# Gate block: two intermediates moved to PSUM, and the second gate eviction moved ahead of the squares

### Which function is being tuned?

```python
# layer 0, on group-normalised x (16 x 128 x 128, 64 complex channels)
fg    = sigmoid(x @ Wf + bf + 2)
inp   = softplus(x @ Wd + bd) * 0.1 * sigmoid(x @ Wi + bi) * (B_f * x)      # complex product with B_f
def step(h_r, h_i):                      # 16 times from zero
    return (fg_r * (Ar*h_r - Ai*h_i) + inp_r,
            fg_i * (Ar*h_i + Ai*h_r) + inp_i)
x = x + h
```

### What does the change do?

`nT` and `T2` are written to the two banks of `pD` instead of SBUF; `pD` then becomes free for the next delta after `e4`, not after `gg`. ScalarE's order becomes `gate(u+2, 0)`, `gate(u+2, 1)`, then the four first squares of unit u+1.

```diff
@@ tensor
                 if u + 1 < UNITS:
-                    pe.wait_ge(g_done, u + 1)
+                    pe.wait_ge(v_done, vn(u, "e4"))
                     delta(u + 1)
@@ scalar, later_squares
-                square("TT", pZ[:, 0, :], t("nT"))
+                square("TT", pZ[:, 0, :], pD[:, 0, :])
-                square("sT", pZ[:, 1, :], t("nT"), scale=-1.0, bias=s["half"][:, :])
+                square("sT", pZ[:, 1, :], pD[:, 0, :], scale=-1.0, bias=s["half"][:, :])
-                square("sq", pZ[:, 0, :], t("T2"), bias=s["half"][:, :])
+                square("sq", pZ[:, 0, :], pD[:, 1, :], bias=s["half"][:, :])
@@ scalar, order
                 if u + 2 < UNITS:
                     gate(u + 2, 0)
+                if u + 2 < UNITS:
+                    gate(u + 2, 1)
                 if u + 1 < UNITS:
                     first_squares(u + 1)
-                if u + 2 < UNITS:
-                    gate(u + 2, 1)
@@ vector
-                step("nT", lambda: tsc(t("nT"), d, 2.0, K0, ALU.mult, ALU.subtract))
+                v.wait_ge(g_done, u + 1)
+                step("nT", lambda: tsc(pD[:, 0, :], d, 2.0, K0, ALU.mult, ALU.subtract))
...
-                v.wait_ge(g_done, u + 1)
                 step("v", lambda: tts(X, gg[:, :], X, ALU.mult))
...
-                step("T2", lambda: tsc(t("T2"), t("D"), -2.0, K0, ALU.mult, ALU.add))
+                step("T2", lambda: tsc(pD[:, 1, :], t("D"), -2.0, K0, ALU.mult, ALU.add))
...
-                step("c1N", lambda: tsc(t("c1N"), t("nT"), -1.0, t("D"), ALU.add, ALU.mult))
+                step("c1N", lambda: tsc(t("c1N"), pD[:, 0, :], -1.0, t("D"), ALU.add, ALU.mult))
...
-                step("e4", lambda: tsc(K1, t("T2"), 1.0, t("E"), ALU.add, ALU.mult))
+                step("e4", lambda: tsc(K1, pD[:, 1, :], 1.0, t("E"), ALU.add, ALU.mult))
@@ gpsimd
                 g.tensor_tensor(w2c(fa[par][:, :]), f, pair(tables[:, 0, :]), ALU.mult).then_inc(p_done, 1)
+                after(g, p_done, pn(u - 1, "d"))
                 g.tensor_tensor(half(t("p")), fr, fim, ALU.mult).then_inc(p_done, 1)
```

More of the change, by code:

```diff
@@ L537, in layer0 @@
         block = ctx.enter_context(nc.Block())
-        NAMES = "p nt0 nt1 d0 d1 nT D E T2 e4 c1M c2M c1N c2N pN1 pN2 alpha beta".split()
+        NAMES = "p nt0 nt1 d0 d1 D E e4 c1M c2M c1N c2N pN1 pN2 alpha beta".split()
         tmp = sb("tmp", [P, len(NAMES), HALF])
@@ L761, in _ @@
             gate(1, 0)
+            gate(1, 1)
             first_squares(0)
-            gate(1, 1)
             for u in range(UNITS):
```

### What does the profiler show before the change?

The page is one execution under the profiler, slowest core; times in us unless marked ns, Lnnn a source line. Parts: engine busy times, 40 slices in busy tenths (PEclk is TensorE's granted clock), DMA queues, the critical chain, the costliest instruction groups (busy, mean ns, idle before and its releaser), DMA issues. The chain is left out here.

```text
span 1263.2 us, 12830 instructions; the slowest of 8 cores (1230.9 to 1263.2 us)
## 1 busy us (share of the span) xinstructions
PE 944.7 (75%) x4424; PEld 647.3 (51%) x4424; DVE 937.9 (74%) x1166; ACT 855.5 (68%) x994; POOL 722.4 (57%) x451
## 2 busy tenths in 40 slices
PE   3856042988888788888888885256888799969995
PEld 2534032666566566666666664122433344449995
DVE  2668935999999999999999998034667758953332
ACT  1657842777787778777877783124767678878784
POOL 0255638578778777877787773023434445528544
PEclk9866556799999999999999998668989999989998
DMA  6788893335455364526445330499999997636767
GB/s 187 233 249 281 282 315 92 71 92 158 125 155 138 103 195 122 165 87 191 125 122 163 112 104 34 143 211 234 220 225 234 233 200 175 146 142 226 218 222 260
DMA packets 128367, 220.76 MB, mean 175 GB/s; under 512 B 4996, under 2 KB 98206, under 8 KB 120350
## 3 DMA queue, kind: packets, MB, share of 16 engines
q1 hardware_dynamic: 128302, 219.94, 63.5%
HBM read 147.83 MB, written 72.09 MB: 174 GB/s over the span
## 5 line engine op out<-in xcount | busy, mean ns | idle before, releaser
L1080 PE MATMUL pC<-xn,tp 112*128 112x512 f32 x512 | 237.5, 620 | 34.9 <-DMA tp<-in_taps 33.4
L1286 POOL TENSOR_SCALAR xn<-xg,rstd_x,nmr_x 112x1024 f32<-112x1024 f32 (+1 forms) x128 | 121.3, 967 | 213.4 <-DMA xg<-x 95.8
L1080 PEld LDWEIGHTS pC<-xn,tp 112*128 112x128 f32 x512 | 98.5, 197 | 163.2 <-issue 114.7
L886 POOL TENSOR_TENSOR fa<-fi,stage 128x1024 f32<-128x1024 f32 x32 | 75.5, 2360 | 150.8 <-ACT fi L714 133.7
L618 PE MATMUL pZ<-first,xnT 128*128 128x256 f32 x512 | 138.4, 395 | 0.0
L726 ACT ACTIVATE ot<-pZ 128x1024 f32<-128x1024 f32 x32 | 62.8, 1962 | 108.9 <-PE pZ L633 98.9
L1415 POOL TENSOR_TENSOR x1t<-x1t,b_o 128x512 f32<-128x512 f32 x64 | 80.5, 1294 | 72.9 <-DMA x1t<-x1n 72.9
L1386 ACT ACTIVATE hT<-dT,bias_o,scale_o 64x512 f32<-64x512 f32 x128 | 100.2, 783 | 30.6 <-PE dT L1359 28.8
L618 PEld LDWEIGHTS pZ<-first,xnT 128*128 128x128 f32 x512 | 102.0, 199 | 24.2 <-issue 2.8
L652 PE MATMUL pZ<-av,kept 128*128 128x512 f32 x128 | 71.6, 642 | 52.5 <-ACT fi L714 45.4
L1132 ACT ACTIVATE zt<-pC 64x512 f32<-64x512 f32 x128 | 75.7, 592 | 45.5 <-PE pC L1080 43.2
(11 more groups left out here) (154 smaller groups left out, 2462.8 us busy)
## 6 DMA issues: line engine op xcount, KB each, us to landing
xg<-x SPq DMA_DIRECT2D x32, 896.0 KB, 11.3
stage<-in_x SPq DMA_DIRECT2D x8, 2048.0 KB, 10.9
stage<-in_x SPq DMA_DIRECT2D x16, 1024.0 KB, 7.1
stage<-btabs SPq DMA_DIRECT2D x64, 256.0 KB, 8.2
x<-ot SPq DMA_DIRECT2D x8, 2048.0 KB
x1t<-x1n SPq DMA_DIRECT2D x16, 1024.0 KB, 7.0
out_y<-x1t SPq DMA_DIRECT2D x16, 1024.0 KB, 9.0
xs<-x SPq DMA_DIRECT2D x29, 512.0 KB, 9.4
```

Source lines behind the costliest of these rows:

```text
L886: g.tensor_tensor(w2c(fa[par][:, :]), f, pair(tables[:, 0, :]), ALU.mult).then_inc(p_done, 1)
L1080: last = pe.matmul(pC[c % NPS][:, :], tp[g % NTP][:, cc, dist, :], xn[g % 2][:, cc, :, :, dist:dist + K], start=dist == 0, stop=dist == 1)
L1286: p.tensor_scalar(view(dst[:, 0, 0, b, to:to + 1], [B * (K + 1), BLK], [BLK * B * (K + 1), CG], [1, k1 - k0]), src[:, :, b, :, k0:k1], rst ...
```

### How fast was the old version?

| what | before |
|---|---|
| median of 3 runs | 1268.93 us (1264.89 to 1271.1) |
| the profiled execution: its time | 1265.04 us |
| its span (slowest core, core 3) | 1263.2 us |
| spans of the other cores | 1230.9 to 1258.9 us |
| PE busy over the span | 944.7 us, 75% |
| DVE busy | 937.9 us, 74% |
| ACT busy | 855.5 us, 68% |
| POOL busy | 722.4 us, 57% |

### What happened to the run time?

New time over old: 1.0065, so slower.

| what | before | after |
|---|---|---|
| median of 20 runs each, taken together | 1258.31 us (1248.36 to 1290.54) | 1267.19 us (1254.64 to 1292.38) |
| ratio | 1 | 1.0065, 95% interval 1.0034 to 1.0097 |
| the profiled execution: its time | 1265.04 us | 1266.91 us |
| its span (slowest core) | 1263.2 us (core 3) | 1265.1 us (core 1) |
| first to last `nT`, median of the 8 cores | 570.6 us | 583.3 us |

The account below looks back on a forecast made before the run. The prediction took VectorE to bound the gate stage at 17.88 us per unit. Its terms, -1.03 + 0.45 + 0.6 = +0.02 us, times 32 came under 1 us, so it forecast 1268 us, range 1251 to 1276.

Parts of the forecast that it names:

- e4: VectorE operation on 512 values (L836) in the gate stage, not a run: forecast from 1.16 to about 0.69 us.
- In the gate stage VectorE sets the pace: Gate stage: one unit takes 17.88 us from `nT` to `nT`, and VectorE hardly idles.
- The saving of 1.03 us per unit: VectorE's `c1N` and `e4`: with one operand in PSUM both fall to about 0.69 us, saving 0.56 + 0.47 us.
- The cost of 0.45 us: Before `nT`: the second gate eviction, 1.00 us, delays `tt` by about 0.75 us and `nT` by about 0.45.
- The cost of 0.6 us: VectorE's `c1M`: GpSimd's `fa` starts about 2.5 us earlier, so `c1M` waits some 0.6 us for its end.
- The sum of these, +0.02 us per unit: Per unit of the gate stage: -1.03 + 0.45 + 0.6 us, times 32 under 1 us; within 0.5% had chance 0.54.
- The step that failed: TensorE's next delta: it now waits for `e4`, but TensorE is busy with the sums until then, costing nothing.
- The way to the other side that I named: Second half of gates late from TensorE: `tt` pushed 1.2 us instead of 0.75, +0.47 x 32; slower had chance 0.13.
- The 1284 us: Kernel time forecast for the slower case, gates late from TensorE, at +0.47 us in each of 32 units.

### Why was the prediction wrong?

The main cause of the measured slowdown is TensorE's clock. In the changed kernel TensorE idles 2.6 us in one piece before the gates of the next unit, and in 12 to 14 of 31 periods its clock then falls to half for about 3.4 us, just while it makes those gates, on which `nT` now waits. With one added wait that holds the sums back and so splits the idle time into 1.4 and 1.2 us, and nothing else, the low stretches vanish from mid-stage, the stage takes 562.1 instead of 583.3 us, and the kernel 1243.97 us. That is 21.2 us, or 1.6 us for each long period (core 1: 19.0 us over 12; core 0: 21.9 over 14), about what half a clock loses in 3.4 us. With the first half of delta computed twice, to fill part of the gap, the stage took 562.6 us and the kernel 1245.94.

Point by point:

- "In the gate stage VectorE sets the pace": true of the kernel before, where it idled 0.1 us before `nT` in a unit of 17.9 us. In the changed kernel, the gate path over TensorE and ScalarE sets the start of each unit, and `nT` waits 1.18 us for it on average.
- The saving of 1.03 us per unit by taking one operand of `c1N` and `e4` out of SBUF: measured 1.08 (1.277 to 0.675 and 1.165 to 0.683 us). The size held. The reason held for `e4`; `c1N` took 0.675 us in the new order even with both inputs still in SBUF, so its share came by either half of the change.
- The cost of 0.45 us since the second gate eviction goes ahead of `tt`: 0.49 us of idle time before `nT` in the changed kernel with its clock kept at full, 0.41 more than the 0.08 before. Held.
- The cost of 0.6 us since `c1M` now meets GpSimd's `fa`: measured 0.47 (0.682 to 1.156 us). Direction right, a little too large. The Trainium skill, page "SBUF — State Buffer", section "Who interferes with whom", says that a VectorE instruction with two SBUF inputs contends with a GpSimd instruction that reads SBUF, over an exclusive lock on a shared pair of ports, and that one with a single SBUF input (outside the modes that use both port pairs) does not. The rows agree: `c1M` with two inputs from SBUF went from 0.68 to 1.16 us when GpSimd's `fa` moved under it (in the unit looked at, `c1M` ended 0.55 us after `fa`), and `e4`, with one of its inputs moved to PSUM, from 1.17 to 0.68.
- The sum of these, +0.02 us per unit, forecast as no change: by the three measured sizes it is -0.20 us, and the periods give about -0.1 at full clock. The changed kernel with the split idle time has a mean period of 17.84 us after the first, the kernel before 17.97 with the few low stretches that it has.
- The step that failed: TensorE's part of the change was put at nothing. "`delta` now waits for `e4`, but TensorE is still busy with the sums until then, so that costs nothing." I took TensorE's timetable as fixed. The sums wait for the second gate eviction, and when that moved ahead by 2.5 us, the sums moved with it; TensorE was done with them before `e4` (it waited for `e4` 5.6 us in 24 units), and after delta it had nothing to do for 2.60 us, until `ba`. The wait for `e4` itself costs nothing, as that longer wait follows it. The long gap does cost: 0.69 us per unit on average (1.18 against 0.49 us before `nT`). The prediction had no term for the clock at all. The profile of before shows it at 1.00 on average in mid-stage, which is a thing that a change can take away, and on two cores it even shows a drop, after a piece of 2.43 or 1.95 us.
- The way to the other side that I named, gates coming late from TensorE, has the right place and the wrong reason: I had them late by their order, and they were late by the clock. The 1284 us were too much because the other terms came out lower than forecast (-0.20 instead of +0.02 us, and a first unit 4.5 us shorter), not because the late gates cost less: on average they cost 0.69 us per unit, not 0.47.

Neither half of the change escapes this. With the PSUM part alone (ScalarE's old order), the full-clock unit is 17.0 to 17.3 us, the best of all, but the idle time collects ahead of the sums (2.6 us on average), the clock falls more often (0.90 of full speed on average in mid-stage, core 0) and the kernel takes 1273.73 us, 1.5% over before. With the order alone (`nT` and `T2` left in SBUF) the gap is 3.7 us and the kernel takes 1307.41 us, 4.4% more. And the kernel before, with nothing changed but TensorE's sums held back until the idle time is one piece of 3.2 to 3.9 us, gets the low stretches too and takes 1320.08 us; 0.5 us per unit of that comes without them.

The Trainium skill, page "TensorE: Matmul & The Clock Gate", section "HAM oscillation — how this bites in real kernels", describes a kernel with short bursts of matmuls and waits for DMA between them, in which each burst starts at the low clock. The trace agrees in part: here too it is the burst behind a wait that runs slow, but the waits are for VectorE, each burst starts at full clock, and only two in five then lose it.

It is not the total of the idle time that matters here (73.8 of 440 us, against 72.9 with the idle time split and no drops) but how it is cut.

The first period, 4.5 us shorter in the changed kernel, is the PSUM part at work where GpSimd has most to do: in the first unit `c1N` and `e4` took 2.75 and 2.23 us before and 0.68 and 0.69 after (medians of the 8 cores), 3.6 us less. It is short with the PSUM part alone too (26.7 us, median) and not with the order alone (30.5 to 32.9), where the two take 2.75 and 2.23 us again. So of the 8.5 us by which the stage of the changed kernel with split idle time beats that of the kernel before, about half comes from its first unit.

What stays open: no run here tells what decides in which unit the clock falls, as the gap is 2.60 us in every unit and the drop comes in only 12 to 14 of them.

### What carries over to other kernels?

When a change lets TensorE finish earlier without giving it the next work earlier, look at where its idle time collects: two short waits that become one long one can cost half the clock in the work behind it, though nothing was added. Before judging a saving on another engine, write down TensorE's own waits for one unit and see which of them move. A wait put in on purpose, or a little useless work in the gap, can be worth more than the change itself: here it turned +0.65% into -0.74% (the wait) and about -1% (the work).
